# A sandwich block (attention and feed-forward) on one core: the last stage in reverse chunk order, its first pieces placed among the last attention steps

**Profiler page.** One profiled execution on the slowest core, in us unless ns is written; L12 is line 12 of the kernel. 1 busy time (PEld: TensorE's weight loads), 2 busy tenths in 40 slices (PEclk: granted clock), 3 DMA queues, 4 the chain that ended last, 5 costly groups with the idle time before them and its releaser, 6 DMA issues.

```text
span 1919.1 us, 41632 instructions
## 1 busy us (share of the span) xinstructions
PE 1808.9 (94%) x16576; PEld 866.1 (45%) x16576; DVE 1564.3 (82%) x1891; ACT 1352.8 (70%) x2702; POOL 311.3 (16%) x631
## 2 busy tenths in 40 slices
PE   5889999999999999999999999999999999789997
PEld 4753333334433333344333333443333333478886
DVE  6678999988889999888899998789998776367774
ACT  3436778877778888877788888777888878443542
POOL 5231000001110000012100000121000001133542
PEclk9969999999999999999999999999999999889999
DMA  6731100110011001000100010001000100000000
GB/s 212 250 128 35 26 2 2 39 30 2 2 36 34 2 3 44 24 2 6 41 23 2 11 41 18 3 10 43 18 1 20 49 24 2 1 12 11 22 22 23
DMA packets 45551, 61.20 MB, mean 32 GB/s; under 512 B 8896, under 2 KB 24640, under 8 KB 45376
## 3 DMA queue, kind: packets, MB, share of 16 engines
q1 hardware_dynamic: 36736, 51.01, 8.4%
q10 hardware_dynamic: 8640, 7.74, 1.3%
HBM read 37.10 MB, written 20.97 MB: 30 GB/s over the span
## 4 chain that ended last, share of the span: by engine, by line
PE 80%; DVE 7%; ACT 6%; DMA 3%; issue 2%; SPq 2%; POOL 0%; DVEq 0%; ACTq 0%
PE ps L856 29%; PE ps L783 23%; PE ps L803 11%; PE ps L921 4%; PE ps L939 4%; DVE mx L1060 4%; ACT prob L621 4%; PE ps L836 2%; PE ps L794 2%; ACT acc_s L627 2%; DMA qs<-shift 1%; DMA x<-in_L_attn_x 1%; PE ps L907 1%; PE ps L723 1%; SPq L393 1%
## 5 line engine op out<-in xcount | busy, mean ns | idle before, releaser
L1060 DVE TENSOR_REDUCE mx<-ps 128x2 f32<-128x1024 f32 (+3 forms) x1152 | 1287.7, 1136 | 199.3 <-PE ps L803 148.7
L621 ACT ACTIVATE prob<-ps 128x512 f32<-128x512 f32 (+3 forms) x2304 | 1168.4, 561 | 331.5 <-PE ps L783 303.4
L856 PE MATMUL ps<-prob,vh 128*17 128x256 f32 x8704 | 685.0, 381 | 13.7 <-ACT acc_s L627 13.4
L783 PE MATMUL ps<-qs,ks 50*128 50x512 f32 (+3 forms) x2304 | 610.1, 478 | 21.3 <-ACT prob L621 16.1
L803 PE MATMUL ps<-ks,qs 48*128 48x512 f32 (+3 forms) x2304 | 495.9, 394 | 7.7 <-DVE mx L1060 6.6
L783 PEld LDWEIGHTS ps<-qs,ks 50*128 50x128 f32 x2304 | 248.2, 184 | 520.4 <-ACT prob L621 454.1
L856 PEld LDWEIGHTS ps<-prob,vh 128*17 128x17 f32 x8704 | 144.5, 95 | 320.7 <-ACT prob L621 164.4
L803 PEld LDWEIGHTS ps<-ks,qs 48*128 48x128 f32 x2304 | 242.0, 189 | 22.5 <-DVE mx L1060 19.2
L509 POOL TENSOR_SCALAR_AFFINE_SELECT prob<-prob 128x256 f32<-128x256 f32 x256 | 104.7, 409 | 517.5 <-ACT prob L621 516.2
L537 POOL TENSOR_TENSOR h_lo<-h_raw,h_hi 128x512 fp32r<-128x512 f32 x64 | 91.6, 1441 | 131.8 <-ACT h_hi L673 130.4
L489 POOL CAST negm_hi<-negm 128x8 fp32r<-128x8 f32 x64 | 12.3, 192 | 486.1 <-ACT prob L621 327.2
(11 more groups left out here) (101 smaller groups left out, 1104.6 us busy)
## 6 DMA issues: line engine op xcount, KB each, us to landing
qk_parts<-parts SPq DMA_DIRECT2D x16, 512.0 KB, 8.3
qk_parts<-qs SPq DMA_DIRECT2D x16, 512.0 KB, 9.5
qs<-qk_parts SPq DMA_DIRECT2D x128, 64.0 KB
ks<-qk_parts SPq DMA_DIRECT2D x128, 64.0 KB
x<-in_L_attn_x SPq DMA_DIRECT2D x8, 512.0 KB, 8.3
qs<-qk_parts SPq DMA_DIRECT2D x128, 32.0 KB
ks<-qk_parts SPq DMA_DIRECT2D x128, 32.0 KB
qs<-shift SPq DMA_DIRECT2D x256, 2.0 KB
```

Source lines behind the costliest of these rows:

```text
L621: nc.scalar.activation(prob[:, s // 2 % QUADS_IN_RING, h, s % 2, col:CH], bank(EXP_BANK + n % EXP_BANKS)[:, col:CH], ACT.Exp).then_inc(sco ...
L783: mm(bank(EXP_BANK + n % EXP_BANKS)[:, col:CH], ks[p % 2][row:row + AUG, j * P:(j + 1) * P], qs[p % 2][row:row + AUG, c * CH + col:(c + 1) ...
L856: last = mm(bank(ACC_BANK)[group:group + HD + 1, first:end], vh[:, 2 * jq + k, 2 * p + h, :], prob[:, q % QUADS_IN_RING, h, k, first:end], ...
L1060: v.tensor_reduce(mx[:, u % 2, :, t, b], ps[:, at:at + 2, 0:cols], axis=AX.X, op=ALU.max).then_inc(ring_read, 1)
```

**Old kernel.**

| | before |
|---|---|
| time, median of 3 runs | 1922.38 us (1913.14 to 1929.07) |
| the profiled execution: its time, its span | 1920.78 us, 1919.1 us |
| TensorE (PE) busy | 1808.9 us, 94% |
| VectorE (DVE) busy | 1564.3 us, 82% |
| ScalarE (ACT) busy | 1352.8 us, 70% |
| GpSimd (POOL) busy | 311.3 us, 16% |
| mean granted clock of TensorE | 0.98 |
| attention's last sums (osum) begin | 1660.53 us |

**Task.**

```python
def attn(x):                                   # b, s, d = 1, 4096, 256; 16 heads of 16
    q, k, v = heads(x @ Wq + bq), heads(x @ Wk + bk), heads(x @ Wv + bv)
    scores = where(causal, q @ k.T * 16 ** -0.5, -1e5)
    return merge(softmax(scores) @ v) @ Wo + bo

x = x + layernorm(attn(layernorm(x)))
x = x + layernorm(relu(layernorm(x) @ W1 + b1) @ W2 + b2)      # 256 -> 1024 -> 256
```

**Change tried.** The last stage takes the chunks in the order in which the last pair of heads finishes them, 7 to 0, and is written out instead of looped. Counted back from the end of the 1152 steps, at step 33 before the end (EARLY) chunk 7 is turned; at EARLY + 3 come its output product and the turn of chunk 6; at EARLY + 5 VectorE begins the residual and both norms of chunk 7; at EARLY + 9 comes chunk 6's output product. In these early norms GpSimd computes (variance + eps) to the power -0.5, where ScalarE's square root and VectorE's reciprocal are used elsewhere. The entries run at one per step to their end (before, more slowly over the last 144 steps), so that none is left in the last 33 steps; the sums of the last units use bank 0 alone. GpSimd's copy of each chunk's attention rows (attn_c) is gone. Of the last chunk each half (2 of 4 tiles) is normalised and stored by itself.

The diff, cut to its core (the new forms of functions that only changed their arguments are left out):

```diff
         rate = 1.0
         if s >= 0:
-            rate = max([1.0 if u_first < NS - TC * (C + 1) * C // 2 else 0.0 for u_first in (s,)] +
-                       [(n - entered) / (d - s + 1) for d, n in due.items() if d >= s and n > entered])
+            rate = max([1.0] + [(n - entered) / (d - s + 1) for d, n in due.items() if d >= s and n > entered])
         first = math.ceil(entered - 1e-9)
         entered = min(float(NS), entered + rate)
         entries_at[s] = range(first, math.ceil(entered - 1e-9))
...
+    ORDER = [c for p, c in UNITS[NU - C:]]
+    EARLY = NS - 33
+    assert EARLY > max(step_of_entry.values()) + 2
+    EARLY_OUT, EARLY_TURN, EARLY_BRANCH, EARLY_OUT2 = EARLY + 3, EARLY + 3, EARLY + 5, EARLY + 9
+
+    TURNS = [("attn", 0), ("attn", 1), ("norm", 0)]
+    for i in range(C):
+        TURNS += [("attn", i + 2)] if i + 2 < C else []
+        TURNS += [("norm", i + 1)] if i + 1 < C else []
+    turned = {what: (n + 1) * KD for n, what in enumerate(TURNS)}
+
     copy_at = {values_step(last_quad[u], 1) + 1: u for u in range(NU)}
     sums_at = {values_step(last_quad[u], 1) + 3: u for u in range(NU)}
     assert len(copy_at) == len(sums_at) == NU
+    late_sums = [u for s, u in sorted(sums_at.items()) if s >= EARLY]
+    assert late_sums == list(range(NU - len(late_sums), NU))
+    assert min(s for s, u in sums_at.items() if u in late_sums) > EARLY_OUT2 - 6
...
+                if i < C - 1:
+                    sp.wait_ge(out_ready, i + 1)
+                    sp.dma_start(tiles(out_v, c), y2[:, :, :]).then_inc(out_stored, 16)
+            for h in range(2):
+                sp.wait_ge(out_ready, C + h)
+                sp.dma_start(out_v[:, ORDER[-1] * TC + 2 * h:ORDER[-1] * TC + 2 * h + 2, :],
+                             y2[:, 2 * h:2 * h + 2, :]).then_inc(out_stored, 16)
+            sp.wait_ge(out_stored, (C + 1) * 16)
...
+            def early_deviation(n):
+
+                pool.wait_ge(stats3, n)
+                g.tensor_scalar(var_eps[:, :], mv[:, :, 1], EPS, None, ALU.add).then_inc(var_ready, 1)
+                pool.wait_ge(var_ready, n + 1)
+                g.tensor_tensor(rstd_early[:, :], var_eps[:, :], minus_half[:, :], ALU.pow).then_inc(std3, 1)
...
                     scale_out(sums_at[s - 1])
-
-            def low_hidden(c):
+                if s == EARLY:
+                    g.memset(minus_half[:, :], -0.5).then_inc(var_ready, 1)
+                if s in (EARLY_BRANCH + 2, EARLY_BRANCH + 7):
+                    early_deviation(1 if s == EARLY_BRANCH + 2 else 2)
...
-            pool.wait_ge(attn_written, NU)
-            with pool.Fori(0, C - 2) as c:
-
-                pool.wait_ge(t3_filled, c * 4 + 4)
-                g.tensor_copy(attn_c[:, :, :], tiles(attn_sb, c + 2)).then_inc(attn_c_ready, 1)
-                low_hidden(c)
-            low_hidden(C - 2)
-            low_hidden(C - 1)
+            for i in range(C):
+                low_hidden(i)
...
+                if s == EARLY + 1:
+                    copy_T3(("attn", 0))
+                if s == EARLY_TURN + 1:
+                    copy_T3(("attn", 1))
...
-            copy_T3(0, row_hi)
-            copy_T3(KD, row_hi)
-            deviation3(1)
-            deviation3(2)
-            copy_T3(2 * KD, xn2T_hi)
-
-
-            def chunk3(c, last=False):
+            copy_T3(("norm", 0))
+            for i in range(C):
                 for f in range(KF):
-                    if f == 4:
-                        deviation3(c * 3 + 3)
-                    relu(c, f)
-                deviation3(c * 3 + 4)
-                if not last:
-                    copy_T3(c * 4 + 6, row_hi)
-                copy_T3(c * 4 + (6 if last else 8), xn2T_hi)
-                deviation3(c * 3 + 5)
-
-            with act.Fori(0, C - 2) as c:
-                chunk3(c)
-            chunk3(C - 2, last=True)
-            for f in range(KF):
-                relu(C - 1, f)
-            deviation3(3 * C)
+                    if f == 4 and i + 1 < C:
+                        deviation3(i * 3 + 3)
+                    relu(i, f)
+                if i + 1 < C:
+                    deviation3(i * 3 + 4)
+                if i + 2 < C:
+                    copy_T3(("attn", i + 2))
+                if i + 1 < C:
+                    copy_T3(("norm", i + 1))
+                    deviation3(i * 3 + 5)
+            for h in range(2):
+                deviation3(3 * C + h, 2 * h, 2 * h + 2)
...
@@ -831,9 +861,13 @@
 
                 r = sums_slot[u]
                 pe.wait_ge(acc_copied, u + 1)
-                pe.wait_ge(ring_read, r - RING_SLOTS + 1)
+                if u in late_sums:
+                    pe.wait_ge(t3_low, turned["attn", 1])
+                    pe.wait_ge(ring_read, r)
+                else:
+                    pe.wait_ge(ring_read, r - RING_SLOTS + 1)
                 for t in range(TC):
-                    last = tr(bank(2 * (r % RING_SLOTS))[:, t * P:(t + 1) * P], acc_s[:, u % 2, t * P:(t + 1) * P],
+                    last = tr(bank(sums_bank(u))[:, t * P:(t + 1) * P], acc_s[:, u % 2, t * P:(t + 1) * P],
                               identf[:, :])
                 last.then_inc(ring_filled, 1)
...
+            def turn(what):
+
+                src = tiles(attn_sb, ORDER[what[1]]) if what[0] == "attn" else xn2
+                for k in range(KD):
+                    for t in range(TC):
+                        last = tr(bank(k)[:, t * P:(t + 1) * P], src[:, t, k * P:(k + 1) * P], identf[:, :])
+                    last.then_inc(t3_filled, 1)
+
+            def attend_out(i):
+
+
+                pe.wait_ge(t3_low, turned["attn", i])
+                if i:
+                    pe.wait_ge(y_evacuated, i * 2)
+                for t in range(TC):
+                    passes = [(a, b, k) for a, b in ((row_hi, wo_hi), (row_hi, wo_lo), (row_lo, wo_hi))
+                              for k in range(KD)]
+                    for n, (a, b, k) in enumerate(passes):
+                        last = mm(bank(2 + t // 2)[:, (t % 2) * D:(t % 2 + 1) * D], a[:, k, t * P:(t + 1) * P],
+                                  b[:, k, :], start=(n == 0), stop=(n == len(passes) - 1))
+                    if t % 2:
+                        last.then_inc(y_filled, 1)
...
+                if s == EARLY:
+                    pe.wait_ge(w3_ready, len(W3_PIECES))
+                    pe.wait_ge(ring_read, sums_slot[late_sums[0]])
+                    pe.wait_ge(attn_written, NU - C + 2)
+                    turn(("attn", 0))
+                if s == EARLY_OUT:
+                    attend_out(0)
+                if s == EARLY_TURN:
+                    pe.wait_ge(t3_low, turned["attn", 0])
+                    turn(("attn", 1))
+                if s == EARLY_OUT2:
+                    attend_out(1)
 
             pe.wait_ge(ring_read, len(ring_fills))
-            pe.wait_ge(attn_written, NU)
-            turn(attn_sb[:, 0:TC, :])
-            attend_out(0)
-            turn(attn_sb[:, TC:2 * TC, :])
-            attend_out(1)
             pe.wait_ge(xn2_ready, 1)
-            pe.wait_ge(t3_low, 2 * KD)
-            turn(xn2)
-            with pe.Fori(0, C - 2) as c:
-                chunk3(c)
-            chunk3(C - 2, last=True)
-            ffn_up(C - 1, 4 * C)
-            ffn_down(C - 1, 0)
-            ffn_down(C - 1, 1)
+            turn(("norm", 0))
+            for i in range(C):
+                ffn_up(i)
+                if i + 2 < C:
+                    if i == 0:
+                        pe.wait_ge(attn_written, NU)
+                    turn(("attn", i + 2))
+                ffn_down(i, 0)
+                if i + 1 < C:
+
+                    pe.wait_ge(xn2_ready, i + 2)
+                    pe.wait_ge(t3_low, turned["norm", i + 1] - KD)
+                    turn(("norm", i + 1))
+                ffn_down(i, 1)
+                if i + 2 < C:
+                    attend_out(i + 2)
...
+            def standard3(src, n, ts=range(TC), early=False):
+
+                for t in ts:
+                    last = v.bn_stats(st6[:, t, :], src(t))
+                link(last, apart=True)
+                for t in ts:
+                    last = v.bn_aggr(mv[:, t, :], st6[:, t, :])
+                last.then_inc(stats3, 1)
+                dve.wait_ge(std3, n)
+                if not early:
+                    link(v.reciprocal(rstd[:, ts[0]:ts[-1] + 1], std[:, ts[0]:ts[-1] + 1]))
+
+            def normal3(dst, src, t, early=False):
+                r = rstd_early if early else rstd
+                return v.tensor_scalar(dst, src, mv[:, t, 0:1], r[:, t:t + 1], ALU.subtract, ALU.mult)
+
+            def attention_branch(i, n, early=False):
+                c = ORDER[i]
+                add_bias3(2, bo_b, y, y_filled, y_evacuated, i)
+                standard3(lambda t: y[:, t, :], n, early=early)
+                for t in range(TC):
+                    last = normal3(y[:, t, :], y[:, t, :], t, early)
+                link(last)
```

(204 more changed lines are left out.)

**Predicted.** TensorE was taken to set the pace where the change acts. 24.8 us off the serial stretch, less 7.9 moved work, plus about 2.5 at the end, netted 19.4; less 3 for waits, this gave 1906 us, range 1893 to 1919.

**Effect.** Run time went down by 0.89%.

| | before | after |
|---|---|---|
| time, median | 1919.54 us (15 runs, 1913.14 to 1931.9) | 1904.71 us (15 runs, 1894.32 to 1909.84) |
| ratio after / before | | 0.9911, 95% interval 0.9891 to 0.9931 |
| the profiled execution's span | 1919.1 us | 1902.2 us |

The account below looks back on a forecast made before the run.

Parts of the forecast that it names:

- serial stretch: From attention's last sums to the second half of the first chunk's down product: 47.6 us become 22.8, 24.8 us less.
- moved work: Among the attention steps: the moved turns and output products still cost TensorE 7.9 us, as attention has next to no idle time.
- waits: Among attention's last steps: 3 us taken off for in-order waits from ScalarE copies, a VectorE branch and GpSimd masks behind norms.
- end: Behind the last matmul, a 9.8 us chain with the store: halved statistics, normalisation, addition and transfer save about 2.5 us.
- The way to the slower side: Output products, norms and sums block each other, attention steps stall 25 us or more, about 1930 us; slower by over 1%: 0.06.
- Taking the maximum products out of the last 33 steps: In attention's last 33 steps: the maximum products taken out only run earlier; no gain or cost was put on them.

**Why the prediction was right.**

The forecast was 1906 us, 0.9% less than before, as the sum of four terms; measured were 1904.71 us and a ratio of 0.9911 (0.9891 to 0.9931). The sum of terms was 16.4 us; between the two profiles it was 16.4 us from the start of the last pair of heads to the end. That the two agree to the tenth is luck: the single terms missed by -1.2 (serial stretch), -0.1 (moved work), -0.8 (waits), +0.5 (end) and +1.6 us, the last one a gain that the sum didn't have, and the 3 us set aside were spent mainly on something else than was said. The medians differ by 14.8 us. The main cause is that the dependent chain behind attention (turn, output product, two norms with a residual, turn, wait for the next chunk's norms) now runs while TensorE has attention steps to do. It was shown twice: with all these pieces put back behind attention and the rest of the change kept, the kernel took 1922.93 us (ratio to before 1.0024, 0.9996 to 1.0051); with only the first chunk's norms put back, 1915.91 us (0.9985, 0.9959 to 1.0011). Their profiled spans were 1914.7 and 1914.6 us, 12.5 and 12.4 over the changed kernel's 1902.2.

Point by point:

- The serial stretch was to shrink by 24.8 us. From the last sums to the second half of the first down product it went from 47.56 to 23.94 us, 23.6 us less. The 1.2 us that are missing stand in the up product, taken at 11.83 us and measured at 13.27 us (1675.00 to 1688.27); the two turns behind it took 0.4 us less than taken. ScalarE's first square root of the last stage needs a load of its table, 1.28 us at 1682.41, ahead of the ReLU that the up product waits for. In the kernel before the same load began at 1671.35 and had ended 2.8 us before VectorE's statistics released the square root (1675.39), so it cost nothing. The Trainium skill, "ScalarE: Activation LUTs", section "Table sets: the hidden batching unit", says that exp and sqrt are in different sets, so that going from one to the other takes a load; by this rule, the trace agrees. Part of what went away was slow clock: the kernel before had TensorE at 1.2 GHz for 17 us of this stretch, with its first output product at 4.59 us where a later one took 2.88; the changed kernel had none.
- TensorE's moved work was to be paid in full, 7.9 us. The two turns and two output products took 8.03 us among the steps.
- 3 us were set aside for waits in the in-order queues. Counted from the start of the last pair of heads, attention ended 11.9 us later, so 3.8 us are beyond the moved work. Most of them are the clock: in that stretch TensorE had its lower level, 1.2 GHz, for 14 us (before: 3 us). The kernel before with only its last stage's loops written out has the same attention code as the kernel before and had 14 us at that level too; it took 186.24 us for the stretch, the kernel before 183.50. Against that the changed kernel's 195.36 us are 9.1 more, of which 8.0 are the moved work. About 2.7 us are the clock, then, and about 1 us, an estimate, is left for waits; 0.6 of it goes with the norms, by the run that put only them behind attention. The size was nearly right, its reason mostly not: the queues hardly blocked each other.
- The halved end was to save 2.5 us. The last stretch fell from 9.83 to 6.86 us; with the last chunk finished whole in the changed kernel it was 9.34 us. So 2.5 us are the halving. With the kernel before's loops written out it was 9.41 us, so the other half microsecond goes with the loops, presumably that of the stores, the only one that reaches the last chunk.
- A gain of 1.6 us between the first and the last down product was not foreseen. A chunk of the last stage takes 28.12 us instead of 28.51. With the loops of the kernel before written out it took 28.43 us, so the loops are 0.08 of the 0.39 us. The changed kernel with all pieces put back behind attention has 28.12 us as well, so the early placement isn't it either. What differs in the trace is GpSimd's copy of the attention rows, dropped by the change: while it runs (1.04 us), VectorE's four normalisations take 1.93 instead of 1.38 us, and the turn behind them starts late. The copy alone was not taken out in a run, and the new order of the chunks came with it, so this cause is read from the trace and not isolated.
- The way to the slower side, queues that block each other for 25 us or more, did not come about. In the last 52 us of the changed kernel's attention (1620 to 1672) the longest piece of the chain off TensorE, but for exponentials, was 0.98 us, two of the moved copies on ScalarE.
- Taking the maximum products out of the last 33 steps was taken as neutral. With that alone in the kernel before, the profiled run took 1.1 us more up to the last sums, with 10 us at the lower clock level instead of 3, which by the price above (2.7 us for 10) cost more than that, and nothing after; the timed runs gave 1924.43 us (ratio 1.0044, 1.0012 to 1.0076). They had a lower mean granted clock, 0.976 against 0.979, and at equal clock their spans equal those of the kernel before. Whether the change of the entries lowers the clock isn't settled.

**What to carry to other kernels.**

When a kernel changes from one stage to the next, look for the stretch where the engine that bounds both stages waits for a chain of other engines. Moving that chain under the previous stage's last steps gains its latency; the bounding engine's own part of it has to be paid where it goes, so subtract it in full. Small hidden things become visible when the stretch closes: a table load that had waited in an idle gap now stands ahead of an instruction that is needed.

When executions of one kernel differ by more than the effect, cut the profile at common marks and compare stretches, and compare timed runs at equal mean clock. The mean also counts slow clock that falls into the engine's waits, so it compares fairly only kernels with like waits.

**What the runs showed of the hardware.**

The spread of the times goes with the clock of TensorE. Among 27 runs of the kernel before, the spans were 1910.5 to 1912.6 us at a mean granted clock of 0.983 to 0.985, and 1927.0 to 1928.6 at 0.971 to 0.972, about 1.3 us for each thousandth. At 0.980 to 0.981 the kernel before took 1916.0 to 1916.3 us, the changed one 1902.6 to 1904.8, the changed one with all early pieces put back behind attention 1914.7 and with only the first chunk's norms put back 1911.5 to 1914.6. So at like clock the change is worth about 13 us, and that is rather too low: in the kernel before 17 us of the slow clock lay in the stretch in which TensorE mostly waited. (The profiled run of the kernel before took 1919.1 us at 0.980, 3 us more than these.) The kernel before with only its maximum products moved earlier took 1911.5 us at 0.984, like the kernel before. What sets the number of half-clock stretches is open.

The clock fell at a moment when the records show TensorE busy. The stretches of the changed kernel (columns as above):

```profile
1650.00:1653.00 3.00, 3.00 (x25) 1.16 (x23) 0.00 (x0) 2.27 (x5) 0.41 (x1) 1.00 0.02 5
1653.00:1656.00 3.00, 2.27 (x21) 0.67 (x20) 0.00 (x0) 2.78 (x6) 0.00 (x0) 1.00 0.00 0
1656.00:1659.00 3.00, 3.00 (x20) 1.43 (x16) 0.65 (x2) 1.43 (x4) 0.82 (x2) 0.53 0.00 0
1659.00:1662.00 3.00, 3.00 (x22) 1.00 (x22) 0.00 (x0) 1.10 (x4) 1.19 (x3) 0.50 0.00 0
1662.00:1665.00 3.00, 3.00 (x20) 0.61 (x20) 0.00 (x0) 1.92 (x4) 0.41 (x1) 0.50 0.00 0
```

Before it fell, TensorE had 0.7 us of idle in 3, waits for an exponential (0.25) and for the copy of the sums' bank (0.48); from 1656 to 1665 it was low while the records show no gap, and eight value products took 0.98 us instead of 0.56. The Trainium skill, "TensorE: Matmul & The Clock Gate", section "What's actually happening", describes a gate with two states, half and full rate, set by how busy the engine has been; the trace agrees on the two levels (0.50 and 1.00), and here a busy share of 1 in the records stood beside the lower one. Between its last sums and its last matmul the changed kernel's profile has no half clock, where the kernel before had it for 17 us, beginning in TensorE's long waits.

A GpSimd instruction slows VectorE's float32 normalisations between two SBUF tiles: in the last stage of the kernel before one of 128x256 took 0.40 us at the least, and up to 0.97 us where it reads the residual sum and 1.48 where it reads the product. With that kernel's loops written out, the four beside GpSimd's 1.04 us copy took 1.93 us, where the changed kernel's, without a copy, took 1.38. The Trainium skill, "SBUF — State Buffer", section "Who interferes with whom", says that VectorE and GpSimd share a pair of ports which the loser waits for; the trace agrees that they collide: the first of the four began 0.23 us into the copy, took 0.96 us and ended 0.15 us behind it. GpSimd's power on a tile of 128x4 took 1.04 us, where ScalarE's square root and VectorE's reciprocal together took 0.50; among the attention steps it stood nowhere on the chain of waits, in the open it cost 0.9 us for each norm.
